# Log differences of an attention kernel: two GpSimd instructions of 256 columns for each head in place of one of 512

## What was changed

In place of one instruction over a head's 2 x 256 columns there are two, over 256 columns each. The semaphore is still raised by the last instruction of the four heads; nothing else differs.

```diff
                 for h in range(4 * g, 4 * g + 4):
-                    last = pool.tensor_tensor(L[:, h, :, :], X[:, h, :, :], L[:, h, :, :], ALU.subtract)
+                    for i in range(2):
+                        last = pool.tensor_tensor(L[:, h, i, :], X[:, h, i, :], L[:, h, i, :], ALU.subtract)
                 last.then_inc(diff_done[g], 1)
```

## What the kernel has to compute

```python
cos = jnp.einsum('bhsd,bhtd->bhst', q, k)
g_dist = jnp.arccos(jnp.clip(cos, -1.0 + EPS, 1.0 - EPS)) * SPHERE_RADIUS
attn_score = (1.0 + g_dist / BANDWIDTH ** 0.5) ** (-D_INTRINSIC - ALPHA)
n_r = jnp.sum(attn_score, axis=-1)
n_c = jnp.sum(attn_score, axis=-2)
...
out = jnp.einsum('bhst,bhtd->bhsd', probs, v)
```

## Baseline

| what | before |
|---|---|
| median of 3 runs | 684.88 us (683.1 to 687.23) |
| the profiled execution | 687.72 us, its span 685.9 us |
| PE busy | 555.9 us, 81% |
| DVE busy | 539.8 us, 79% |
| ACT busy | 494.7 us, 72% |
| POOL busy | 203.3 us, 30% |
| POOL, line 393 | 128 instructions, 167.4 us, mean 1344 ns |
| chain that ended last | PE 38%, DVE 30%, ACT 21%, POOL 3% |

### Profiler output for the unedited kernel

How to read it: one execution, slowest core, us unless ns; L and a number is a source line. 1 busy time by engine, 2 the same in 40 slices (tenths; PEclk the granted TensorE clock), 3 DMA queues, 4 the chain that set the end, 5 groups by cost and what they waited for, 6 DMA issues and landing times.

```text
span 685.9 us, 11895 instructions
## 1 busy us (share of the span) xinstructions
PE 555.9 (81%) x4648; PEld 326.0 (48%) x4648; DVE 539.8 (79%) x1174; ACT 494.7 (72%) x421; POOL 203.3 (30%) x169
## 2 busy tenths in 40 slices
PE   2427486799899899979977989898889998797994
PEld 0213152355355355536543554455456565475773
DVE  6998979978998999998889879969776799702441
ACT  1489878899999998999989979998983342131110
POOL 0173065028105601820480092029000000071144
PEclk9998579899899989989998999999999999799898
DMA  8600000000000000000000000000000700026000
GB/s 261 140 0 1 0 1 0 1 2 1 0 2 1 1 1 1 2 0 1 1 2 0 1 2 2 0 2 1 1 1 34 244 2 2 1 84 198 27 20 26
DMA packets 15529, 18.34 MB, mean 27 GB/s; under 512 B 1779, under 2 KB 11305, under 8 KB 15474
## 3 DMA queue, kind: packets, MB, share of 16 engines
q1 hardware_dynamic: 14034, 14.93, 7.6%
q0 software_dynamic: 1440, 2.65, 1.2%
HBM read 11.58 MB, written 6.60 MB: 27 GB/s over the span
## 4 chain that ended last, share of the span: by engine, by line
PE 38%; DVE 30%; ACT 21%; issue 4%; DVEq 3%; POOL 3%; DMA 0%; ACTq 0%; SPq 0%; POOLq 0%
DVE X L1003 5%; PE psS L1926 4%; DVE negm L1114 3%; ACT L L538 3%; ACT L L532 3%; ACT E L465 3%; ACT L L516 3%; PE psW L1956 3%; ACT L L522 3%; DVE ncol L1024 2%; PE psO L1940 2%; POOL L L393 2%; ACT L L505 2%; ACT X L506 2%; PE psW L1868 2%
## 5 line engine op out<-in xcount | busy, mean ns | idle before, releaser
L393 POOL TENSOR_TENSOR L<-X,L 128x512 f32<-128x512 f32 x128 | 167.4, 1344 | 311.2 <-ACT X L506 311.2
L1003 DVE TENSOR_SCALAR X<-psC 128x1024 f32<-128x1024 f32 x64 | 77.9, 1217 | 8.6 <-PE psC L1800 4.8
L1114 DVE TENSOR_REDUCE negm<-psW 128x1 bf16<-128x512 f32 x120 | 76.7, 684 | 7.3 <-PE psW L1897 7.3
L1024 DVE TENSOR_REDUCE ncol<-L 128x8 f32<-128x2048 f32 x32 | 72.6, 2280 | 3.8 <-ACT L L538 3.8
L505 ACT ACTIVATE L<-X 128x2048 f32<-128x2048 f32 x32 | 60.8, 1901 | 14.6 <-DVE X L1003 12.3
L465 ACT ACTIVATE E<-psS 128x1024 f32<-128x1024 f32 x56 | 56.9, 1017 | 13.4 <-PE psS L1926 13.2
L516 ACT ACTIVATE L<-L 128x2048 f32<-128x2048 f32 x32 | 59.9, 1902 | 5.3 <-POOL L L393 5.2
L1940 PE MATMUL psO<-E,V 128*32 128x256 f32 x1024 | 61.6, 382 | 2.3 <-DVE o2T L1126 2.3
L1926 PE MATMUL psS<-qf,kf 64*128 64x256 f32 x448 | 61.4, 395 | 0.0
L538 ACT ACTIVATE L<-L 128x2048 f32<-128x2048 f32 x32 | 60.6, 1906 | 0.3
L506 ACT ACTIVATE X<-X 128x2048 f32<-128x2048 f32 x32 | 60.7, 1896 | 0.0
(11 more groups left out here) (223 smaller groups left out, 1061.7 us busy)
## 6 DMA issues: line engine op xcount, KB each, us to landing
x_slots<-aoT SPq DMA_DIRECT2D x1, 2248.8 KB, 13.0
X<-in_w SPq DMA_DIRECT2D x1, 2048.0 KB, 11.3
L<-x_slots SPq DMA_DIRECT2D x7, 257.0 KB, 3.6
out_x<-L SPq DMA_DIRECT2D x4, 256.0 KB, 2.4
tok<-in_x SPq DMA_DIRECT2D x1, 896.0 KB, 6.7
kcs<-in_b SPq DMA_DIRECT2D x1, 512.0 KB, 3.3
L<-x_slots SPq DMA_DIRECT2D x7, 64.2 KB, 3.5
cst_s<-in_cst SPq DMA_DIRECT2D x1, 396.0 KB
```

What stands on the lines that cost most here:

```text
L393: last = pool.tensor_tensor(L[:, h, :, :], X[:, h, :, :], L[:, h, :, :], ALU.subtract)
L1003: dve.tensor_scalar(X[:, 4 * g + 2 * pair:4 * g + 2 * pair + 2, :, :].rearrange("p a b c -> p (a b c)"), psC[:, :, :].rearrange("p a b -> ...
L1024: dve.tensor_reduce(out=ncol[:, hs, :], in_=L[:, hs, :, :], op=ALU.add, axis=AX)
L1114: dve.tensor_reduce(out=negm[:, k // 2 % 2, at:at + 1], in_=w, op=ALU.max, axis=AX, negate=True).then_inc(read, 1)
```

## Measured

Slower: a run takes 1.6% more time than it did.

The changed kernel takes 696.99 us (median of 4 runs, 696.01 to 699.6), beside 685.51 us for the kernel before, run beside it: a ratio of 1.0155, with a 95% interval of 1.0128 to 1.0183. The change made the kernel slower by about 11 us.

The account below looks back on a forecast made before the run. No single engine was taken to bound the kernel: PE, DVE and ACT hand head groups on, with ACT sometimes waiting for POOL. The sum was 684.9 - 5 (shorter DVE waits) + 3 (added instructions) = 683 us, between 678.5 and 688.

Parts of the forecast that it names:

- At most 0.1 us for each added instruction, about 3 us in all.: POOL's differences: fixed cost added 128 times, 0.8 us per eight-head run; four or five runs ACT waits for pass it on.
- the four waits of 5.2 us: ACT before tanh: idle 5.2 us in all, in four places, for POOL's differences in the profile before the change.
- DVE's waits should about halve, which frees some 10 us, and half of that lies on the path.: DVE's SBUF-only operations beside POOL: waits estimated at 20 us halve with half-length POOL instructions; 5 us saved.
- The rival in the prediction: POOL runs before tanh or clip each pass on 1.2 us or more: 689 us; slower by over 0.5% given 0.19.

## Looking back

### Why the prediction was wrong

**Main cause.** Splitting each head's subtraction into two made GpSimd's runs longer by 0.14 us for each added instruction, and the run, not GpSimd's total, lies on the path: ScalarE's tanh of a group starts when that group's differences are done. Eight heads took 11.05 us in place of 9.91, sixteen about 23 us in place of 20.3 to 20.8, ScalarE's wait for them rose from 5.2 to 14.8 us, and the kernel from 685.5 to 697.0 us. Adding an instruction of one column ahead of each undivided head gave the same loss (698.1 us, ratio 1.016). Cutting the head to 448 columns as well, so that the runs had their old length with the 256 instructions kept, brought the time to 689.0 us (1.0033), though some of that may come from shorter holds of VectorE, which was busy 535.3 us there and 542.3 us with the undivided heads. So longer runs are enough for most of the loss. They are not all that the split does: with the halves kept and cut to 224 columns, the runs had their old length and the time still came to 695.5 us, because short GpSimd instructions kept VectorE operations out for up to 11.59 us. By an estimate from the traces (below, under what stays open) the longer runs cost the changed kernel some 9 us, the operations that were kept out some 4 us, and shorter waits gave back some 4 us.

**"At most 0.1 us for each added instruction, about 3 us in all."** The cost was right in kind, but two sizes in it were off. An added instruction costs 0.14 us; the record of a one-column memset (0.11 us) is not the spacing of subtractions. The larger miss is on which runs count. The prediction took the four waits of 5.2 us in the profile before as the places that can pass the cost on, at 0.8 us for a run of eight heads. But in batches 5 to 7 sixteen heads run back to back, so that the added cost is 16 x 0.14 = 2.3 us for a run, and waits that had been hidden by a small margin came to light: eight in place of four. The waits before show where there is no slack, not where there is little.

The Trainium skill's page "GPSIMD Engine Reference", section 2.1, puts the cost of finding and calling an instruction's code on GpSimd's cores at tens of cycles for each instruction. The trace shows 0.14 us for one more instruction, all included; no run here shows that part by itself.

**"DVE's waits should about halve, which frees some 10 us, and half of that lies on the path."** This step failed in its outcome. DVE's busy time fell by 3.6 us only. The mechanism is there: ln's mean fell from 718 to 511 ns, and by batch 2 the changed kernel was 2.9 us ahead (its run began at 147.40 us, before at 150.30 us). Where the runs kept their old length and nothing was kept out (halves of 224 columns, and one VectorE operation moved to ScalarE), a lead of 3.9 us stood at batch 5, so that even the size forecast for the path, 5 us, was near. What the step missed is that the end of a POOL instruction need not let DVE in. With short instructions DVE was at times kept out until POOL's whole run was over: a two-column operation that takes 0.17 us by itself took 2.89 and 2.75 us in the changed kernel, which took back 5.3 us of what VectorE had gained, and by the starts of the runs some 4 us of lead were lost in the two batches where that happened. With halves of 224 columns one such operation took 11.59 us, and that kernel stayed at 695.5 us although its runs were as short as before. With that operation moved to ScalarE, others were kept out for 12 to 14 us.

The Trainium skill's page "SBUF — State Buffer", section "SBUF: two separate sides", says that a VectorE operation with two inputs in SBUF or in a 2-port mode and a GpSimd instruction take one shared pair of ports as an exclusive lock, held for the whole instruction, and that the loser blocks until the first is done. The profile before agrees, with waits of at most 1.1 us beside instructions of 1.24 us, and so does one instruction of 2048 columns for four heads, where VectorE's longest such operation took 5.44 us and the kernel 726.7 us. The halves do not: there the loser lost again and again, past the end of one GpSimd instruction after another. VectorE's clip, which reads PSUM, took 1.23 us at most in the changed kernel, as in the kernel before.

**The rival in the prediction** (0.15 us or more for each instruction, passed on by every run, VectorE's gain lost in slack: 689 us) named the right mechanism at nearly the right price, and was still 8 us short: it had the runs of eight heads, not those of sixteen, and no operation that is kept out. VectorE's gain was not lost in slack as it had it; it showed as the lead above.

**What stays open.** How the 11 us of the changed kernel divide is an estimate from single executions; executions of the kernel before spread from 683.1 to 689.4 us. Three kernels with the held operation moved to ScalarE had nothing kept out before the differences of batch 5, which began at 337.72 us with undivided heads, 333.84 us with halves of 224 columns and 338.34 us with the full halves: I put the 3.9 us between the first two down to shorter waits, and the 4.5 us between the last two to longer runs. The changed kernel began them at 342.22 us, 3.9 us later still, about the 4.3 us that it lost in the two batches where an operation was kept out. From there to its last differences, with nothing kept out, its lag on the kernel before grew from 6.2 to 10.6 us, which I put down to the longer runs of sixteen heads. So the longer runs cost some 9 us, the two operations some 4 us, and the shorter waits gave back some 4 us; the other 1.7 us are the distance of the two undivided kernels at batch 5. No kernel has the full halves with nothing kept out to its end, and it was not tried which spacing of POOL's instructions keeps DVE out.

TensorE's mean granted clock was 0.925 of full speed in the profile before and 0.909 after, but it does not order the times: the changed kernel took 696.24 us at 0.884 and 697.74 us at 0.909, and the kernel with a one-column instruction ahead of each undivided head lost as much at 0.922 (698.37 us).

### What to carry to other kernels

An engine that is 30% busy can still bound the kernel: ask how long its run between "input ready" and "result wanted" is, and multiply a fixed cost by the instructions of that run. For a POOL instruction that runs beside VectorE the size is a trade: 2048 columns held VectorE up for 4 us at a time (1.058), 256 columns paid the fixed cost twice and at times kept VectorE out for a whole run (1.016), and 512 was the best of the three sizes here.

### What was not expected of the hardware

A VectorE operation can lose to a run of short GpSimd instructions until the run ends. At 224 columns, with starts 0.62 us apart, an operation of 0.17 us took 11.59 us, past some 18 hand-overs. In the kernel before, with 512 columns, the same operation took 1.1 us at most.
